# One copy of the neighbour lists with 36 slots a row, and 20 units of x normalized ahead of the others' statistics

## The chip, the cores and the metric

One core of a Trainium2 chip runs the whole program in one launch. The metric is the device time in microseconds, the median of several executions. The names of the engines in the profile are PE (TensorE), DVE (VectorE), ACT (ScalarE), POOL (GpSimd) and SP (SyncE, which here only issues DMA transfers).

## What is computed

`x` has 6250 nodes of 256 features; `src`, `dst` and `edge_type_11` have 106250 entries: 50000 random edges in both directions and one loop a node, sorted by `dst`. Cut to what matters:

```
xn = layernorm(x)
w = alpha[edge_type]
gnn = segment_sum(w * (xn @ W)[dst], src) + segment_sum(w * (xn @ W)[src], dst) + bias
q, k, v = heads(xn @ Wqkv);  q = softmax over features;  k = softmax over nodes
mix = layernorm_gamma(((k^T v) q) @ Wout)
x = x + gnn + mix
z = layernorm(x)
x = x + shared_mlp(z) + the two best of four expert MLPs of z, weighted by a softmax gate
```

The graph part needs for each node a weighted sum over its neighbours in both directions. As every edge stands in the list in both directions, the kernel goes over the sorted entries once, gathers the row of `src` for each, and must find the weight of the reverse entry too.

## The kernel before

**The table.** A DRAM tensor `table` has one row a node: 256 normalized features, and behind them the node's list, pairs of a key (source and destination packed) and a weight, `SLOTS` of them. A gather thus brings a neighbour's features and its list in one row of `ROW = D + 2 * SLOTS` floats. VectorE then looks in the list for the key of the reverse entry (`weigh`: compare, multiply by the weights, reduce), adds the two weights, and makes from them a one-hot matrix with which TensorE sums the gathered rows (`sums`). One `weigh` treats 7 gathers of 128 rows; there are 119.

**The lists.** In the preparation the sorted keys and weights stand in SBUF as `list_s`, 119 rows of 896 pairs (`NG`, `GE`). SP stores them to `list_dram`, then GpSimd gathers from there, for 49 blocks of 128 nodes, the pairs from each node's first one on (line 630), and SP puts these lists into the table (`store_lists`, in four pieces). Before, a gather could begin only at a row of `list_dram`, 48 pairs long. So the array was stored in four copies shifted by 12 pairs, and VectorE worked out copy and row from a node's start (`start_f`, `fix_f`, `twelfth`, `copy_i`). GpSimd waits on `e_st` for these stores.

**The normalization.** x comes in 5 chunks of 10 units (a unit is 125 nodes), two transfers a chunk. ScalarE takes mean and squares of units 0 to 19 (`squares`, semaphore `n_ssq`), VectorE the statistics of units 20 to 49 (`bn_stats`). VectorE makes all 50 units' deviations (`rsqrt`), signals `n_rstd`; ScalarE normalizes units 0 to 19 (`norm`), VectorE the others. SP stores the chunks into the table (`store_xn`). Then TensorE turns the units, ScalarE and VectorE copy the turned pairs in turn (`copy_turned`), TensorE makes the keys (`keys_t`), which ScalarE copies over x's place in SBUF once all stores of x have landed (`n_store`).

**Order.** Each engine has its own program, in written order, and waits on semaphores. The main loop counts steps. Every four steps stand for one `weigh` and 7 gathers; beside them, by tables of step numbers, run the keys' exponentials, the keys' product with x (25 loads `xn_in` of table rows, lines 547 and 1526), the queries, and the MLPs. GpSimd does nothing in this loop but the 831 gathers of line 650 into a ring of 28 slots; it may run two bodies of 14 ahead of the sums (`g_mm`). VectorE also makes 39 comparisons of keys with those k places on (`same`, k below `HALO`), which serve to find inputs that the fast way does not handle; for such inputs there is a slow path behind a flag.

## Time and profile before

| | us |
|---|---|
| median of 3 runs | 1303.41 |
| lowest and highest | 1300.93, 1305.61 |
| the profiled execution, its time | 1302.81 |
| its span, first to last instruction | 1301.1 |
| busy: PE, DVE, ACT, POOL | 999.1, 908.2, 399.6, 900.9 |

The profile is of one execution. Busy time is what an engine's instructions took, without the pauses between them; an arrow in its rows (`<-`) names what ended an idle stretch. "issue" stands for time in which the engine waited for nothing that the profile shows.

### The profile page before, as it was taken

The numbers are of one execution on the slowest core, as the hardware profiler recorded it, in microseconds if no ns is written. First come the engines' busy times: TensorE is split into PE (matmuls) and PEld (weight loads), VectorE is DVE, ScalarE is ACT, GpSimd is POOL, SyncE is SP. The second block draws the span as 40 slices with busy tenths as digits, with TensorE's granted clock in tenths as the row PEclk, the third lists the DMA queues.
The fourth block names the chain that finished last, engine by engine and source line by source line (L and its number), as shares of the span: only waits on it lengthen the run. The fifth ranks groups of instructions, "written<-read, shape, count | busy, mean of one in ns | idle before, by whom it ended". The sixth has DMA issues, their size and how long they took to land.

```text
span 1301.1 us, 17109 instructions
## 1 busy us (share of the span) xinstructions
PE 999.1 (77%) x5052; PEld 659.1 (51%) x5052; DVE 908.2 (70%) x2732; ACT 399.6 (31%) x1543; POOL 900.9 (69%) x900
## 2 busy tenths in 40 slices
PE   6047977864577988788888988887977788778777
PEld 3034455642355655555555655555655465455454
DVE  7464587369777787877777788777777786687721
ACT  6553261121223322333233322333231333222211
POOL 5475777667777777777777777777777777777200
PEclk9559998987788898899898988899978898888877
DMA  7876566665666666666666666666666666665310
GB/s 167 222 213 192 148 191 193 185 197 150 177 175 171 179 178 173 182 183 191 181 180 182 179 178 174 185 184 189 178 176 176 180 172 182 182 185 167 90 39 18
DMA packets 128227, 222.54 MB, mean 171 GB/s; under 512 B 26058, under 2 KB 86371, under 8 KB 128132
## 3 DMA queue, kind: packets, MB, share of 16 engines
q0 software_dynamic: 54752, 152.23, 42.0%
q1 hardware_dynamic: 73236, 69.18, 18.7%
q8 instruction: 42, 0.69, 0.2%
q14 instruction: 53, 0.43, 0.1%
q10 hardware_dynamic: 144, 0.01, 0.0%
HBM read 188.52 MB, written 32.82 MB: 170 GB/s over the span
## 4 chain that ended last, share of the span: by engine, by line
POOL 33%; PE 19%; DVE 16%; issue 15%; DMA 12%; ACT 3%; SPq 2%; DVEq 0%; ACTq 0%
POOL gath L650 33%; PE bank L1503 4%; PE bank L1482 3%; DMA gath<-table,cols 3%; DMA xn_in<-table 3%; DVE found L1105 2%; DMA agg_dram<-s_out 2%; PE bank L1455 2%; DMA base_dram<-region 2%; PE bank L1420 2%; DVE hot L1117 1%; DMA region<-base_dram 1%; DVE hot L1119 1%; DMA region<-in_x_dram 1%; PE bank L1631 1%
## 5 line engine op out<-in xcount | busy, mean ns | idle before, releaser
L650 POOL DMA_INDIRECT gath<-table,cols x831 | 836.5, 1007 | 269.7 <-issue 244.7
L1503 PE MATMUL bank<-gath,hot 128*64 128x256 f32 x1898 | 291.9, 459 | 167.2 <-DVE hot L1119 167.0
L1503 PEld LDWEIGHTS bank<-gath,hot 128*64 128x64 f32 x1898 | 149.7, 162 | 285.2 <-DVE hot L1119 194.1
L791 ACT ACTIVATE region<-bank,head 125x32 f32<-125x32 f32 x400 | 110.3, 345 | 4.7 <-DVE head L1201 4.7
L1103 DVE TENSOR_TENSOR match<-gath,rkey 128x336 f32<-128x336 f32 (+1 forms) x119 | 59.9, 504 | 67.3 <-DMA gath<-table,cols 65.7
L1105 DVE TENSOR_REDUCE found<-match 128x14 f32<-128x686 f32 (+1 forms) x119 | 103.1, 867 | 4.1
L791 ACT ACTIVATION_READ_ACCUMULATOR region<-bank,head 125x1 f32 x400 | 99.2, 266 | 0.0
L1631 PE MATMUL bank<-region 128*128 128x250 f32 x400 | 97.9, 389 | 0.0
L844 ACT ACTIVATE region<-bank,sb_s 128x250 f32<-128x250 f32 x24 | 11.3, 470 | 263.6 <-PE bank L1671 247.3
L1119 DVE TENSOR_TENSOR hot<-hot,wall 128x512 f32<-128x512 f32 (+1 forms) x120 | 83.3, 694 | 4.1
L1117 DVE TENSOR_TENSOR hot<-iota_w,rel 128x512 f32<-128x512 f32 (+1 forms) x120 | 82.9, 691 | 4.1
L1631 PEld LDWEIGHTS bank<-region 128*128 128x128 f32 x400 | 75.0, 196 | 17.3 <-issue 9.6
L1455 PE MATMUL bank<-ident,region 125*128 125x125 f32 x400 | 66.9, 301 | 12.0 <-issue 7.1
L1526 PE MATMUL bank<-ek,xn_in 125*128 125x256 f32 x200 | 55.6, 427 | 25.3 <-DMA xn_in<-table 23.0
L630 POOL DMA_INDIRECT gath<-list_dram,ek x49 | 47.7, 973 | 37.0 <-DMA list_dram<-gath 22.4
L1455 PEld LDWEIGHTS bank<-ident,region 125*128 125x128 f32 x400 | 48.4, 153 | 39.8 <-issue 36.2
L781 ACT COPY s_out<-bank 128x256 f32<-128x256 f32 (+1 forms) x60 | 24.2, 403 | 138.7 <-PE bank L1503 138.7
L1104 DVE TENSOR_TENSOR match<-match,gath 128x336 f32<-128x336 f32 (+1 forms) x119 | 60.9, 512 | 4.1
L1222 DVE TENSOR_REDUCE gh<-region 125x2 f32<-125x8 f32 x25 | 4.0, 160 | 84.1 <-ACT region L833 84.0
L804 ACT COPY region<-bank 128x500 f32<-128x500 f32 x25 | 14.4, 575 | 155.6 <-PE bank L1455 155.6
L1526 PEld LDWEIGHTS bank<-ek,xn_in 125*128 125x128 f32 x200 | 40.1, 210 | 38.0 <-issue 25.7
L1671 PE MATMUL bank<-region 128*125 128x256 f32 x192 | 54.2, 404 | 0.0
(255 smaller groups left out, 1713.1 us busy)
## 6 DMA issues: line engine op xcount, KB each, us to landing
gath<-table,cols POOLq DMA_INDIRECT x831
agg_dram<-s_out SPq DMA_DIRECT2D x119, 64.0 KB
xn_in<-table SPq DMA_DIRECT2D x25, 250.0 KB
region<-in_x_dram SPq DMA_DIRECT2D x25, 250.0 KB
region<-agg_dram SPq DMA_DIRECT2D x25, 250.0 KB
base_dram<-region SPq DMA_DIRECT2D x25, 250.0 KB
region<-base_dram SPq DMA_DIRECT2D x25, 250.0 KB
out_dram<-region SPq DMA_DIRECT2D x25, 250.0 KB
```

The costliest lines, as they stand in the source:

```text
L650: pool.indirect_dma_start(gath[:, BT * par + i], None, table[0:N, :], bass.IndirectOffsetOnAxis(ap=cols[:, b, i:i + 1], axis=0)).then_inc( ...
L791: last = act.activation(q_e[0:U, s, h * DH:(h + 1) * DH], bank[6][0:U, s * D + h * DH:s * D + (h + 1) * DH], ACT.Exp, bias=head[0:U, 0, i: ...
L1103: do(V.tensor_tensor(eq, rows[:, :, :, 0], mine.unsqueeze(2).to_broadcast([P, n_, SLOTS]), ALU.is_equal))
L1104: do(V.tensor_tensor(pr, eq, rows[:, :, :, 1], ALU.mult))
L1105: do(V.tensor_reduce(found[:, b:b + 2, c0:c1:by], match[:, :, 0:n_], AX.X, ALU.add))
L1117: do(V.tensor_tensor(to, iota64.unsqueeze(1).to_broadcast([P, count, WINDOW]), rel[:, b, sl].unsqueeze(2).to_broadcast([P, count, WINDOW]) ...
L1119: return V.tensor_tensor(to, to, wall[:, b, sl].unsqueeze(2).to_broadcast([P, count, WINDOW]), ALU.mult)
L1455: last = pe.transpose(to[:, o + k * k_step + s * U:o + k * k_step + s * U + U], tile(s, k), ident[0:U, 0:U])
L1503: last = M(bank[par][WINDOW * h:WINDOW * h + WINDOW, 0:D], hot[:, k % 4, i], gath[:, slot, 0:D], start=(s == (1 if b == h == 0 else 0)), s ...
L1526: last = M(bank[7][:, i * D:i * D + D], xn_in[0:U, n % 3, s, i * P:i * P + P], ek[0:U, n % 2, s], start=(n == 0 and s == 0 and i == 0), st ...
L1631: last_ = M(bank[banks(job)[3 + half]][:, (e % 2) * U2:(e % 2) * U2 + U2], ew1_s[:, k, e], z_t[:, k], start=(k == 0), stop=(k == K2 - 1))
L1671: last_ = M(to, own_e2t[:, q, c], ew3_s[:, q], start=False, stop=(q == NE // 2 - 1))
```

## The change

`SLOTS` goes from 48 to 36, as does `HALO` from 40. `list_dram` is one array of pairs, stored once by two transfers, and a list gather may begin at any pair; the fillings, the shifted copies and six of VectorE's seven index operations go. A table row has 328 floats instead of 352. VectorE makes the deviations of units 0 to 19 as soon as it has the statistics of unit 25 and ScalarE its squares, and those of units 20 to 49 at the old place. ScalarE normalizes 0 to 19 on the first signal, copies the key columns, and normalizes 20 to 29 on the second; VectorE is left with 30 to 49. SP stores chunks 0 and 1 ahead of the first piece of lists, then 2, 3, 4.

```diff
--- before.py
+++ after.py
@@ -64,28 +64,26 @@
     LT = -(-LAST // P)
     assert NG % 2 == 1 and NG < P and LT < GT and GE < 1 << POS_BITS
     WINDOW = 64
-    SLOTS, SHIFT = 48, 12
-    COPIES = SLOTS // SHIFT
-    HALO = 40
+    SLOTS = HALO = 36
     GC = NG + 1
     ROW = D + 2 * SLOTS
     BT = 2 * GT
     STEPS = 8
     TOTAL = STEPS * (BODIES - 1) + LT + 1
     NB = -(-N // P)
-    LROWS = -(-(NG * GE + SLOTS) // SLOTS)
     SEGS, ROUNDS = 2, 4
     SEG, CAP = GE // SEGS, 8 * ROUNDS
     LEFT = 8
     QUARTS = [0, 16, 32, 44, NB]
     PADS = NG * GE - E
-    assert PADS >= SLOTS + SHIFT and COPIES == 4 and 1 << 4 == 2 * LEFT
+    assert PADS >= SLOTS and 1 << 4 == 2 * LEFT
     SLACK = 46
     RATE = (N * GE) / float(E)
     CHUNK = 10
     CHUNKS = UNITS // CHUNK
     ACT_STAT = 2 * CHUNK
-    ACT_NORM = 2 * CHUNK
+    ACT_NORM = 3 * CHUNK
+    EARLY = ACT_STAT + CHUNK // 2
     QUADS = -(-PAIRS // 2)
     ACT_REL = 7
     MCOLS = 8 + HALO
@@ -166,7 +164,7 @@
         ctx.enter_context(nc.allow_non_contiguous_dma(reason="bias columns of a few hundred elements"))
 
         table = nc.dram_tensor("table", (NB * P, ROW), F32).ap()
-        list_dram = nc.dram_tensor("list_dram", (COPIES * LROWS, 2 * SLOTS), F32).ap()
+        list_dram = nc.dram_tensor("list_dram", (NG * GE, 2), F32).ap()
         agg_dram = nc.dram_tensor("agg_dram", (N + P, D), F32).ap()
         base_dram = nc.dram_tensor("base_dram", (N, D), F32).ap()
 
@@ -343,10 +341,6 @@
         one_c = small(SA * 8).rearrange("p (s c) -> p s c", c=8)
         one_b = low2[:, 0:SA * NB].rearrange("p (s b) -> p s b", b=NB)
         spot = low2[:, SA * NB:SA * NB + SA * P].rearrange("p (s a c r) -> p s a c r", s=SEGS, a=3, c=8)
-        start_f = small(NB)
-        fix_f = small(NB)
-        twelfth = small(NB).bitcast(I32)
-        copy_i = small(NB).bitcast(I32)
         index = small(NB).bitcast(I32)
         ctx_t = low2[:, 0:K2 * P].rearrange("p (k n) -> p k n", k=K2)
         lnbuf = found[:].rearrange("p b t -> p (b t)")[:, 0:6 * UNITS].rearrange("p (i u) -> p i u", i=6)
@@ -443,26 +437,11 @@
                 load_x(c)
 
 
-            sp.wait_ge(s_const, 2)
-            for j in range(COPIES):
-                rest = 2 * (LROWS * SLOTS - NG * GE + j * SHIFT)
-                sp.dma_start(bass.AP(tensor=list_dram.tensor, offset=2 * (j + 1) * LROWS * SLOTS - rest,
-                                     ap=[[rest, 1], [1, rest]]), iota_c[0:1, 0:rest]).then_inc(e_st, 16)
             sp.wait_ge(e_w, 2)
             sp.wait_ge(e_lkey, 1)
-            for j in range(COPIES):
-                for p0, p1 in ((0, 112), (112, NG)):
-                    at_ = (j * LROWS * SLOTS - j * SHIFT + p0 * GE) * 2
-                    if p0 == 0 and j:
-                        skip = j * SHIFT
-                        sp.dma_start(bass.AP(tensor=list_dram.tensor, offset=at_ + 2 * skip,
-                                             ap=[[2 * GE, 1], [1, 2 * (GE - skip)]]),
-                                     list_s[0:1, skip:GE]).then_inc(e_st, 16)
-                        p0, p1, at_ = 1, 113, at_ + 2 * GE
-                    elif j:
-                        p0, at_ = 113, at_ + 2 * GE
-                    sp.dma_start(bass.AP(tensor=list_dram.tensor, offset=at_, ap=[[2 * GE, p1 - p0], [1, 2 * GE]]),
-                                 list_s[p0:p1]).then_inc(e_st, 16)
+            for p0, p1 in ((0, 112), (112, NG)):
+                sp.dma_start(bass.AP(tensor=list_dram.tensor, offset=2 * GE * p0, ap=[[2 * GE, p1 - p0], [1, 2 * GE]]),
+                             list_s[p0:p1]).then_inc(e_st, 16)
             for c in range(3, CHUNKS):
                 load_x(c)
             sp.dma_start(wqkv_s[:], wqkv.rearrange("(k p) n -> p k n", p=P)).then_inc(s_wq, 16)
@@ -482,8 +461,10 @@
                 b0, b1 = QUARTS[q], QUARTS[q + 1]
                 sp.wait_ge(i_list[q], 16 * (b1 - b0))
                 sp.dma_start(lt[:, b0:b1, D:ROW], lists[:, b0:b1]).then_inc(i_lst, 16)
+            store_xn(0)
+            store_xn(1)
             store_lists(0)
-            for c in (0, 2, 3, 1, 4):
+            for c in (2, 3, 4):
                 store_xn(c)
             store_lists(1)
             store_lists(2)
@@ -624,7 +605,7 @@
                                pattern=[[1, NE], [-1, NE]], channel_multiplier=0).then_inc(s_const, 1)
 
             pool.wait_ge(i_index, 1)
-            pool.wait_ge(e_st, 16 * (4 * COPIES - 1))
+            pool.wait_ge(e_st, 32)
             for b in range(NB):
                 quart = sum(b >= q for q in QUARTS[1:])
                 pool.indirect_dma_start(lists[:, b], None, list_dram[:, :],
@@ -719,7 +700,7 @@
                 act.activation(x_all[0:U, u], x_all[0:U, u], ACT.Identity, bias=lnbuf[0:U, 5, u:u + 1],
                                scale=lnbuf[0:U, 4, u:u + 1]).then_inc(n_xa, 1)
             act.wait_ge(n_rstd, 1)
-            for u in range(ACT_NORM):
+            for u in range(ACT_STAT):
                 norm(u)
 
 
@@ -731,6 +712,10 @@
                 last.then_inc(t_ca, 1)
             for n, (to, o, b0) in enumerate(((rkey, 0, 5), (wfw, 0, 3), (rel, 1, 5))):
                 act.wait_ge(t_turn, n + 2)
+                if n == 1:
+                    act.wait_ge(n_rstd, 2)
+                    for u in range(ACT_STAT, ACT_NORM):
+                        norm(u)
                 by_tile(to, o, b0, 4, 0)
                 by_tile(to, o, b0 + 1, 3, 4)
             edge = bank[7][:, 0:GC].rearrange("p (b h) -> p b h", h=2)
@@ -979,13 +964,7 @@
             t.mark(V.tensor_copy(r0_f[0:GC, 0:1], dst_s[0:GC, 0:1]))
             do(V.tensor_scalar(r0_f[0:GC, 1:2], dst_s[0:GC, GE:GE + 1], float(N - 1), None, ALU.min))
             dve.wait_ge(i_start, 1)
-            do(V.tensor_scalar(start_f, bank[2][:, 0:NB], 0.0, float(NG * GE - SLOTS - SHIFT), ALU.max, ALU.min))
-            do(V.tensor_scalar(twelfth, start_f, 1.0 / SHIFT, -0.5 + 0.5 / SHIFT, ALU.mult, ALU.add))
-            do(V.scalar_tensor_tensor(fix_f, twelfth, -float(SHIFT), start_f, ALU.mult, ALU.add))
-            do(V.scalar_tensor_tensor(twelfth, fix_f, float(SHIFT) - 0.5, twelfth, ALU.is_gt, ALU.add))
-            t.mark(V.tensor_scalar(copy_i, twelfth, COPIES - 1, None, ALU.bitwise_and))
-            do(V.tensor_scalar(twelfth, twelfth, 2, None, ALU.logical_shift_right))
-            V.scalar_tensor_tensor(index, copy_i, float(LROWS), twelfth, ALU.mult, ALU.add).then_inc(i_index, 1)
+            V.tensor_scalar(index, bank[2][:, 0:NB], 0.0, float(NG * GE - SLOTS), ALU.max, ALU.min).then_inc(i_index, 1)
             t.mark(V.tensor_scalar(rel_g[0:GC, 0:GE], dst_s[0:GC, 0:GE], r0_f[0:GC, 0:1], None, ALU.subtract))
             t.mark(V.tensor_scalar(rel_g[0:GC, GE:GE + P], dst_s[0:GC, GE - P:GE], r0_f[0:GC, 1:2], None, ALU.subtract))
             t.mark(V.tensor_copy(srcf[0:GC], src_s[0:GC, 0:GE]))
@@ -996,10 +975,28 @@
             V.tensor_scalar(r0_f[0:GC, 0:1], r0_f[0:GC, 0:1], float(N - 1), None, ALU.min).then_inc(t_in, 1)
 
 
+            mean, var, rs, nmr, dif = (lnbuf[0:U, i] for i in (1, 2, 4, 5, 3))
+
+            def rsqrt(y, a, v):
+                do(V.tensor_scalar(y.bitcast(I32), v.bitcast(I32), 1, None, ALU.logical_shift_right))
+                do(V.tensor_scalar(y.bitcast(I32), y.bitcast(I32), -1.0, float(0x5F3759DF), ALU.mult, ALU.add))
+                for _ in range(3):
+                    do(V.tensor_tensor(a, y, y, ALU.mult))
+                    do(V.scalar_tensor_tensor(a, a, -0.5, v, ALU.mult, ALU.mult))
+                    do(V.scalar_tensor_tensor(y, a, 1.5, y, ALU.add, ALU.mult))
+
+            def deviations(of):
+                do(V.tensor_scalar(var[:, of], var[:, of], 1.0 / D, EPS, ALU.mult, ALU.add))
+                rsqrt(rs[:, of], newton[0:U, of], var[:, of])
+                V.tensor_tensor(nmr[:, of], mean[:, of], rs[:, of], ALU.mult).then_inc(n_rstd, 1)
             for c in range(ACT_STAT // CHUNK, CHUNKS):
                 dve.wait_ge(s_x[c], 32)
                 for u in range(CHUNK * c, CHUNK * c + CHUNK):
                     t.mark(V.bn_stats(stat_all[0:U, u - ACT_STAT], x_all[0:U, u]))
+                    if u == EARLY:
+                        dve.wait_ge(n_ssq, ACT_STAT)
+                        t.settle()
+                        deviations(slice(0, ACT_STAT))
             t.settle()
 
             def unsorted():
@@ -1008,7 +1005,6 @@
                                           accum_out=viol[0:NG, 0:1]))
                 do(V.scalar_tensor_tensor(v, dst_s[0:NG, HALO:GE + HALO], 0.0, dst_s[0:NG, 0:GE], ALU.add, ALU.is_equal,
                                           accum_out=viol[0:NG, 4:5]))
-            dve.wait_ge(n_ssq, ACT_STAT)
             unsorted()
 
 
@@ -1022,25 +1018,14 @@
 
             own = slice(ACT_STAT, UNITS)
             st = stat_all[0:U]
-            mean, var, rs, nmr, dif = (lnbuf[0:U, i] for i in (1, 2, 4, 5, 3))
             t.mark(V.tensor_tensor(dif[:, own], st[:, :, 1], st[:, :, 4], ALU.subtract))
             t.mark(V.tensor_tensor(mean[:, own], st[:, :, 1], st[:, :, 4], ALU.add))
             do(V.tensor_tensor(var[:, own], st[:, :, 2], st[:, :, 5], ALU.add))
             t.mark(V.tensor_scalar(mean[:, own], mean[:, own], -0.5, None, ALU.mult))
             do(V.scalar_tensor_tensor(dif[:, own], dif[:, own], 0.25 * D, dif[:, own], ALU.mult, ALU.mult))
             do(V.tensor_tensor(var[:, own], var[:, own], dif[:, own], ALU.add))
-            do(V.tensor_scalar(var, var, 1.0 / D, EPS, ALU.mult, ALU.add))
-
-            def rsqrt(y, a, v):
-                do(V.tensor_scalar(y.bitcast(I32), v.bitcast(I32), 1, None, ALU.logical_shift_right))
-                do(V.tensor_scalar(y.bitcast(I32), y.bitcast(I32), -1.0, float(0x5F3759DF), ALU.mult, ALU.add))
-                for _ in range(3):
-                    do(V.tensor_tensor(a, y, y, ALU.mult))
-                    do(V.scalar_tensor_tensor(a, a, -0.5, v, ALU.mult, ALU.mult))
-                    do(V.scalar_tensor_tensor(y, a, 1.5, y, ALU.add, ALU.mult))
-            rsqrt(rs, newton[0:U], var)
-            V.tensor_tensor(nmr, mean, rs, ALU.mult).then_inc(n_rstd, 1)
-            dve.wait_ge(n_rstd, 1)
+            deviations(own)
+            dve.wait_ge(n_rstd, 2)
             for u in range(ACT_NORM, UNITS):
                 V.tensor_scalar(x_all[0:U, u], x_all[0:U, u], mean[:, u:u + 1], rs[:, u:u + 1], ALU.add,
                                 ALU.mult).then_inc(n_xv, 1)
```

SP's queue, from the lists' stores to x's. `list_dram<-gath` are stores of lists, `region<-in_x_dram` loads of x, `table<-gath` list pieces, `table<-region` stores of normalized x. Before, from the last stores of lists on:

```order
L458 DMA list_dram<-gath 1x1720
L464 DMA list_dram<-gath 112x1792
L464 DMA list_dram<-gath 6x1792
L440 DMA region<-in_x_dram 112x10x256
L440 DMA region<-in_x_dram 13x10x256
L440 DMA region<-in_x_dram 112x10x256
L440 DMA region<-in_x_dram 13x10x256
L468 DMA wqkv_s<-in_L_mix_Wqkv_dram 128x2x768
L484 DMA table<-gath 128x16x96
L477 DMA table<-region 112x10x256
L477 DMA table<-region 13x10x256
```

And now, from the last load of x's first three chunks on:

```order
L434 DMA region<-in_x_dram 13x10x256
L443 DMA list_dram<-gath 112x1792
L443 DMA list_dram<-gath 7x1792
L434 DMA region<-in_x_dram 112x10x256
L434 DMA region<-in_x_dram 13x10x256
L434 DMA region<-in_x_dram 112x10x256
L434 DMA region<-in_x_dram 13x10x256
L447 DMA wqkv_s<-in_L_mix_Wqkv_dram 128x2x768
L456 DMA table<-region 112x10x256
L456 DMA table<-region 13x10x256
L456 DMA table<-region 112x10x256
L456 DMA table<-region 13x10x256
L463 DMA table<-gath 128x16x72
```

Two stores of lists are left of eleven, and the stores of x's chunks 0 and 1 (four transfers) have moved ahead of the first piece of lists.

VectorE, the statistics of x (`s_out` holds them, `found` the deviations). Before, behind the last edge column:

```order
L996 TENSOR_SCALAR r_f<-r_f 120x1
L1002 BN_STATS s_out<-region 125x6 x30
L1007 SCALAR_TENSOR_TENSOR turned,viol<-gath 119x896
L1009 SCALAR_TENSOR_TENSOR turned,viol<-gath 119x896
L1020 TENSOR_SCALAR cols<-bank 128x4x60 x2
L1020 TENSOR_SCALAR cols<-bank 128x3x60 x2
```

And now:

```order
L975 TENSOR_SCALAR r_f<-r_f 120x1
L995 BN_STATS s_out<-region 125x6 x6
L989 TENSOR_SCALAR found<-found 125x20
L981 TENSOR_SCALAR found<-found 125x20
...
L986 SCALAR_TENSOR_TENSOR found<-newton,found 125x20
L991 TENSOR_TENSOR found<-found 125x20
L995 BN_STATS s_out<-region 125x6 x24
```

After 6 of its 30 statistics it works on the deviations of 20 units (13 operations, of which the first two and, behind the gap, the last two stand here), and only then does the other 24.

ScalarE, normalizing (`region<-region,found`) and the copies of edge columns. Before, from the last square on:

```order
L710 ACTIVATE wall,found<-region,found 125x256 x10
L719 ACTIVATE region<-region,found 125x256 x20
L730 COPY rkey<-bank 128x4x60 x2
L730 COPY rkey<-bank 128x3x60 x2
L730 COPY wfw<-bank 128x4x60 x2
L730 COPY wfw<-bank 128x3x60 x2
L730 COPY rel<-bank 128x4x60 x2
```

And now, from the first copy of the key columns on, which the same 20 units precede:

```order
L700 ACTIVATE region<-region,found 125x256 x20
L711 COPY rkey<-bank 128x4x60 x2
L711 COPY rkey<-bank 128x3x60 x2
L700 ACTIVATE region<-region,found 125x256 x10
L711 COPY wfw<-bank 128x4x60 x2
L711 COPY wfw<-bank 128x3x60 x2
L711 COPY rel<-bank 128x4x60 x2
L711 COPY rel<-bank 128x3x60 x2
```

Ten units have come in between the key columns and the weight columns.

## Rows read from the trace of the kernel before

**Rows 1.** The page: span, busy time by engine, costliest line.
```profile
span 1301.1 us, 17109 instructions
...
PE 999.1 (77%) x5052; PEld 659.1 (51%) x5052; DVE 908.2 (70%) x2732; ACT 399.6 (31%) x1543; POOL 900.9 (69%) x900
...
L650 POOL DMA_INDIRECT gath<-table,cols x831 | 836.5, 1007 | 269.7 <-issue 244.7
```

**Rows 2.** Line 650's query: ns min/median/max, first and last start in us.
```profile
L650 POOL DMA_INDIRECT gath<-table,cols x831: 940/946/1832, 115.8 to 1213.5; - x167
```

**Rows 3.** GpSimd's timeline, preparation: start, us, instruction, idle before.
```profile
45.91 1.18 POOL L630 DMA_INDIRECT gath<-list_dram,ek  x1 [22.42 <-DMA list_dram<-gath]
...
107.24 0.94 POOL L630 DMA_INDIRECT gath<-list_dram,ek  x1 [0.30 <-issue]
115.83 0.94 POOL L650 DMA_INDIRECT gath<-table,cols  x1 [7.65 <-DMA table<-gath]
```

**Rows 4.** GpSimd's timeline around its two stops.
```profile
248.05 0.94 POOL L650 DMA_INDIRECT gath<-table,cols  x1 [5.18 <-PE bank L1503]
...
269.77 0.94 POOL L650 DMA_INDIRECT gath<-table,cols  x1 [4.58 <-PE bank L1503]
```

**Rows 5.** Waits from 165 to 275: us in total, times, longest.
```profile
PE bank L1526 <- DMA xn_in<-table: 20.9, 15, 4.1
...
POOL gath L650 <- PE bank L1503: 9.8, 2, 5.2
```

**Rows 6.** SP's queue, timeline of the preparation.
```profile
31.04 0.67 SPq L464 DMA_DIRECT2D list_dram<-gath  x2
...
39.08 1.51 SPq L464 DMA_DIRECT2D list_dram<-gath  x2
...
76.47 24.27 SPq L477 DMA_DIRECT2D table<-region  x10
100.79 12.20 SPq L484 DMA_DIRECT2D table<-gath  x3
```

**Rows 7.** VectorE's timeline, last statistics, deviations, normalizing.
```profile
60.09 3.37 DVE L1002 BATCH_NORM_STATS2 s_out<-region 125x6 f32<-125x256 f32 x10 [4.06 <-DMA region<-in_x_dram]
...
71.12 0.21 DVE L1042 TENSOR_TENSOR found<-found 125x50 f32<-125x50 f32 x1
71.37 9.78 DVE L1045 TENSOR_SCALAR region<-region,found 125x256 f32<-125x256 f32 x30
```

**Rows 8.** ScalarE's timeline, squares to the first turned copy.
```profile
49.52 0.19 ACT L710 ACTIVATION_READ_ACCUMULATOR wall<-region,found 125x1 f32 x1
71.42 9.94 ACT L719 ACTIVATE region<-region,found 125x256 f32<-125x256 f32 x20 [21.71 <-DVE found L1042]
81.27 1.56 ACT L730 COPY rkey<-bank 128x240 f32<-128x240 f32 x4
...
84.98 1.58 ACT L730 COPY rel<-bank 128x240 f32<-128x240 f32 x4 [0.70 <-PE bank L1439]
...
86.56 0.61 ACT L742 COPY turned<-bank 128x500 f32<-128x500 f32 x1
```

**Rows 9.** The chain that ended last, stretch 0 to 330.
```profile
104.91 20.14 PE bank L1482 x48
```

**Rows 10.** VectorE's timeline, first and last matching.
```profile
127.73 0.51 DVE L1103 TENSOR_TENSOR match<-gath,rkey 128x336 f32<-128x336 f32 x1
...
128.82 0.87 DVE L1105 TENSOR_REDUCE found<-match 128x14 f32<-128x686 f32 x1
...
1218.39 0.41 DVE L1103 TENSOR_TENSOR match<-gath,rkey 128x240 f32<-128x240 f32 x1
...
1219.28 0.67 DVE L1105 TENSOR_REDUCE found<-match 128x10 f32<-128x490 f32 x1
```

**Rows 11.** Windows: busy us (instructions) by engine, clock, DMA share, GB/s.
```profile
116.00:165.00 49.00, 38.96 (x124) 18.21 (x122) 29.34 (x67) 11.37 (x21) 37.41 (x39) 0.93 0.57 153
...
275.00:600.00 325.00, 248.04 (x1320) 162.54 (x1321) 252.73 (x759) 93.95 (x449) 250.28 (x246) 0.87 0.62 178
```

## The prediction

> **What bounds the kernel now.** Read the page's head and its costliest line first. The span is 1301.1 us, and one line of GpSimd, the 831 gathers of table rows, holds 836.5 us of it with 269.7 us idle ahead of it, 244.7 of which is "issue" [rows 1, 2]. So GpSimd emits a gather, pauses 0.30 us, and emits the next (median 0.946 us each), from 115.8 to 1213.5 with hardly a break. This pace does not look like one of bytes: the gathers of 384-byte lists take 0.94 us too, where those of 1408-byte rows take 0.946 [rows 2, 3]. From the first gather of table rows to the last, 1098 us pass; 831 times 0.946 + 0.305 is 1039.6; about 50 us are gathers that took longer than the median, and about 9 are two real waits, 5.18 us at 248.05 and 4.58 us at 269.77, less the usual pause in each [rows 4]. Both are for TensorE's sums [rows 4, 5]. Before 115.8 lies the preparation, behind 1214.4 a tail of 86.7 us.
>
> The reader should therefore look at three places: what lets the first gather start (the preparation), what stops the gathers later (the two waits), and what stretches single gathers (the 50 us).
>
> **The preparation, by its two chains.** GpSimd's chain: the lists are written to DRAM by SP from 31.04 on, eleven transfers; GpSimd waits for them 22.42 us, until 45.91, and issues 49 list gathers, the last at 107.24; then it waits for the last pieces of lists to be put into the table and starts at 115.83 [rows 3, 6]. From the last list gather's issue to the first table gather are 8.6 us. The other chain: VectorE cannot finish the statistics before the last chunk of x has come (it starts on it at 60.09), has the deviations at 71.33, ScalarE then normalizes 20 units in 9.94 us, copies the turned columns, and makes its first copy of turned x at 86.56 [rows 7, 8]. TensorE's turning and the first keys follow; the first 24 key blocks end at 125.05 [rows 9], and VectorE matches the first lists at 127.73, without having waited for their gathers [rows 10].
>
> **The change part by part.** *One copy of the lists.* SP's queue loses 4 filling transfers and 9 of the 11 stores; about 0.85 MB are left of 3.3. The two stores need some 1 us to issue. Their landing is not in the trace; I bound it: the old last store was issued at 40.59 and GpSimd went on at 45.91, 5.3 us later, with 3 MB ahead of it in the queues. At the rate of the later stores of x (6.4 MB in 24.27 us, 264 GB/s [rows 6]) 0.85 MB take 3.2 us, and with 2 us for the way to the semaphore it is 36.5; the bounds are 34 and 40. GpSimd's list gathers thus begin 9.4 us sooner (6 to 12), end 9.4 sooner at about 98.8, and with the same 8.6 us behind them the first table gather comes at 106.4. This needs every store of x to be done by then, below. The six index operations taken from VectorE are worth nothing by themselves: they end before the stores land. Cover gone, they would be 1.3 us.
>
> *Early statistics.* The last two chunks of x are now issued 8 us sooner and have 2.5 MB less ahead of them, so they land near 42 and 47, and no wait for x is left on VectorE. Instead it waits in the middle of chunk 2 for ScalarE's squares, which end at 49.71 [rows 8]. What is queued behind that wait: the other 24 statistics and all that follows. It then does 13 small operations on 20 columns, 0.24 us apart (the last row of that kind takes 0.21 us [rows 7]), 3.1 us, to 52.9; 24 statistics at 0.337 us, to 61.0. Before, they ended at 63.46. So this is 2.5 us sooner in spite of the block put in between. The same work as before then brings the second signal at 68.8 instead of 71.3.
>
> *ScalarE.* Its 20 units run from 53 to 63, under VectorE's statistics: free. The key columns are copied next (1.5 us), free too. At 68.8 it has 10 units left, 5.0 us, then two groups of copies, 1.5 and 1.6 us [rows 8]: 77.0. Before it was 86.56. The gain of 9.6 us is 2.5 from VectorE, 5.0 from the units moved, and the rest from the key copies and TensorE's turning behind them, which lay between the groups. VectorE's share falls from 30 units to 20, 6.5 us [rows 7], to 75.3, so it is ready for its own turned copies.
>
> *Order of the stores.* Two chunks go out at 58 and 63, ahead of the first piece of lists (ready near 61, nobody waits for it). Chunk 2 waits for ScalarE until 73.8; three chunks at 4.85 us each end at 88.4 and land by 92. Key copies, which overwrite x, can start at 96 without the small wait they have now, and list piece 3 is ready at 103. So the stores are covered by GpSimd's list gathers; without that cover each chunk would cost 4.85 us.
>
> Both chains move by nearly the same, 9.4 and 9.6 us. I carry 9.6, for the reason in the next part.
>
> *36 slots.* Of matching, two operations go from 336 to 252 elements and one reduction from 686 to 518. The rows of both widths, 0.51 and 0.41 us for 336 and 240, 0.87 and 0.67 for 686 and 490 [rows 10], give 0.42 and 0.70. That is 0.09 + 0.09 + 0.17 = 0.35 us a matching, 119 times 41.6 us of VectorE, and four checks of equal neighbours less (some 1.1 us each). Nearly all of it becomes idle time, since VectorE waits for gathers. It counts twice early, where VectorE and TensorE lead (0.7 us), and about once at the end (0.4 us).
>
> *Gathers and DMA.* A row is 1312 bytes, not 1408. GpSimd's 0.946 us don't see it, so nothing is counted for the pace. The DMA engines are 0.62 busy in the steady part [rows 11], which covers it both ways.
>
> *Stretched gathers.* They come with a busy VectorE: a gather averaged 0.96 us (37.41/39) with VectorE 60% busy, and 1.02 (250.28/246) with 78% [rows 11]. VectorE loses about 46 of its 908 us [rows 1], 5.1%; of 50 us that is 2.5, and 2.2 of it falls behind 269. The bounds are 0 and 6. I take 2.2. The Trainium skill, "SBUF — State Buffer", section "Who interferes with whom", says that a VectorE operation with one SBUF input outside the two-port modes leaves GpSimd alone, and one with two inputs holds up a GpSimd instruction that reads SBUF. By it only the matching's two-input operations and the checks count, 26 us of some 390 by my sum over such lines, and the term would be near 3.4 us rather than 2.5; which kinds stretch a gather, these rows don't tell.
>
> *Who leads until 270.* GpSimd may run two bodies ahead of the sums. It stood still at 248 and 269 because TensorE was late, and TensorE was late through the loads of normalized x for the keys' product: 20.9 us of its waits between 165 and 275 are for these [rows 5]. So up to 270 it is TensorE's chain that decides, and GpSimd's own start may slip by up to 9 us there without cost, once the first gathers are in time. TensorE's chain starts 9.6 + 0.7 us sooner. Whether its 110 us stretch becomes shorter is unknown: fewer bytes of gathers compete, but rows start elsewhere. I take 1 us off, and keep -8 (all the waiting gone) and +5 as its bounds.
>
> **Sum.** 9.6 + 0.7 + 1.0 + 2.2 + 0.4 = 13.9 us off the profiled execution's 1302.8, which is 1288.9. The median of the three times shown is 1303.4, only 0.6 above, so that would be 1289.5 by it; I write 1289. About 0.3%, 3.9 us, is what a measurement of this kernel can tell from no change.
>
> **Rivals.** *The waits at 248 and 269 vanish.* If the loads meet less traffic, GpSimd loses its two stops, 9.2 us, and its start decides: 9.4 + 9.2 + 2.5 + 0.4 = 21.5, 1281. For it: the loads are late by up to 4 us each. Against: their order on SP, behind stores of sums that wait for each other, is the same. 0.12.
>
> *The load stretch takes some back.* It gets 3 to 5 us longer and nothing is gained from stretched gathers: 1292 to 1296. The Trainium skill, "DMA: Bandwidth & Descriptors", section "How a descriptor splits into AXI transactions", has reads begin at 256-byte borders. Rows of 1408 bytes begin 0 or 128 bytes behind one, rows of 1312 at any multiple of 32. By that rule 1024 bytes cost 35.5 beats instead of 34 and a gathered row 44.5 instead of 46; no row of this trace shows it. 0.18.
>
> *The preparation moves by half.* The lists land at 40 or the three late chunks go out at 170 GB/s instead of 264, so the key copies wait until 99: 3 to 6 us lost, 1292 to 1295. 0.08, in the same band.
>
> *The DMA engines become the bound: slower.* Rows that begin at odd multiples of 32 bytes make each gathered row cost more engine time. With 0.62 busy, the gathers' pace holds until DMA time grows 1.6-fold; at 1.7-fold a gather costs 1.39 us instead of 1.32, 831 of them 58 us, less 14: 1347. For it: nothing in this kernel is placed so, thus no row excludes it. Against: a factor of that size for 32 bytes. 0.05.
>
> *The change doesn't do what it says.* If a node had more than 36 edges, the careful path would run, far beyond 2000 us. Counting the reference's destinations gives at most 35. Or the first part hides behind something unseen and the time stays within 0.3%: 0.04.
>
> **Chances.** The forecast itself (1284 to 1291) 0.53, vanished waits 0.12, the two partial cases 0.26, unchanged 0.04, slower 0.05. Of the partial ones some 0.03 end within 0.3% of before. So faster 0.88, same 0.07, slower 0.05. The range takes the first three groups: from 1280, a little under the fastest case, to 1297, above the partial ones; 0.1 to 0.15 is left out.
>
> **What would show it.** First list gather at 36 to 38, first table gather at 105 to 108, nothing but the last list piece ahead of it; ScalarE's first ten normalized units by 58, its first copy of turned x at 77; VectorE without a wait for x, but idle until 49.7; first matching near 118; 0.42 and 0.70 us in matching; gathers still 0.946 in the median; last gather near 1200. Wrong would be: a median over 0.96, a stop of GpSimd for gathers' space after 300, a first keys copy that waits for stores, or a stretch to the last load (277 now) that ends later than 268.

## The result, and the profile after

| | before | after |
|---|---|---|
| median, us | 1306.59 | 22718.18 |
| lowest and highest, six times each | 1300.93, 1313.76 | 22710.4, 22727.01 |

The changed kernel takes 17.42 times as long, with an interval of 17.376 to 17.469. (Of the later executions of the kernel before, two of 1316.3 and 1318.0 us ran in a slower state, at a granted clock of 0.86, and are left out of every comparison below.) The output is the same, and the time is not that of the gathers. The page of the changed kernel says where it went: busy times, the engines' share of the chain, and the costliest lines (busy us, mean ns of one, idle time before).

```profile
span 22716.8 us, 125207 instructions
...
PE 5652.7 (25%) x15502; PEld 2913.6 (13%) x15502; DVE 6606.0 (29%) x33989; ACT 564.4 (2%) x1953; POOL 6455.4 (28%) x10980
...
issue 70%; POOL 20%; PE 5%; DVE 2%; DMA 1%; POOLq 1%; ACT 1%; SPq 0%; DVEq 0%; ACTq 0%
...
L1736 PE MATMUL bank<-gath 128*128 128x256 f32 x3360 | 2043.3, 712 | 4003.8 <-DMA gath<-table,gath 4003.8
L655 POOL DMA_INDIRECT agg_dram<-gath x1680 | 2661.3, 1584 | 657.2 <-issue 657.2
...
L648 POOL DMA_INDIRECT gath<-table,gath x1680 | 1666.7, 992 | 508.4 <-issue 508.4
```

Look at the counts before the times. Lines 648 and 655 ran 1680 times each, and the kernel before has neither in its profile: GpSimd had 900 instructions [rows 1] and has 10,980. 1680 is 60 bodies of 14 columns, twice: the slow path behind the flag makes one round for each column and direction. No engine is busy for more than 29%, and 70% of the chain is "issue": a serial loop, each step of which waits for the last. VectorE's timeline shows where it sets in (start, us, instruction), then GpSimd's:

```profile
1274.93 0.69 DVE L1246 TENSOR_TENSOR region<-bank,region 125x512 f32<-125x512 f32 x1 [8.27 <-PE bank L1656]
1275.78 0.48 DVE L1326 MEMSET region<- 125x512 f32 x1 [0.15 <-issue]
```

```profile
1190.77 0.95 POOL L631 DMA_INDIRECT gath<-table,cols  x1 [0.30 <-issue]
1335.79 0.18 POOL L644 TENSOR_TENSOR gh_p<-ones 1x1 f32<-1x1 f32 x1 [144.07 <-DMA agg_dram<-region]
```

Line 1246 writes the last result of the fast way, at 1274.9 us. The memset of line 1326 is the first instruction under the flag. The fast way had thus done everything, some 20 us sooner than before (where the same operation stands at 1295.3), and then the kernel began again the slow way.

The fast part of this same trace answers to the rows of before: the gathers' line ([rows 2]), the preparation on GpSimd ([rows 3]), SP's queue ([rows 6]), VectorE ([rows 7, 10]) and ScalarE ([rows 8]).

```profile
L631 POOL DMA_INDIRECT gath<-table,cols x831: 940/946/1842, 102.3 to 1190.8; - x167
```

```profile
36.07 1.23 POOL L611 DMA_INDIRECT gath<-list_dram,ek  x1 [12.61 <-DMA list_dram<-gath]
...
96.85 0.94 POOL L611 DMA_INDIRECT gath<-list_dram,ek  x1 [0.30 <-issue]
...
102.27 0.94 POOL L631 DMA_INDIRECT gath<-table,cols  x1 [4.48 <-DMA table<-gath]
...
251.13 0.94 POOL L631 DMA_INDIRECT gath<-table,cols  x1 [2.11 <-PE bank L1488]
```

```profile
56.78 5.88 SPq L456 DMA_DIRECT2D table<-region  x4
62.70 1.42 SPq L463 DMA_DIRECT2D table<-gath  x1
72.31 11.58 SPq L456 DMA_DIRECT2D table<-region  x6
85.24 14.37 SPq L463 DMA_DIRECT2D table<-gath  x3
```

```profile
51.55 7.93 DVE L995 BATCH_NORM_STATS2 s_out<-region 125x6 f32<-125x256 f32 x24
...
67.20 6.71 DVE L1030 TENSOR_SCALAR region<-region,found 125x256 f32<-125x256 f32 x20
...
116.26 0.42 DVE L1088 TENSOR_TENSOR match<-gath,rkey 128x252 f32<-128x252 f32 x1
...
117.17 0.69 DVE L1090 TENSOR_REDUCE found<-match 128x14 f32<-128x518 f32 x1
```

```profile
51.73 9.94 ACT L700 ACTIVATE region<-region,found 125x256 f32<-125x256 f32 x20 [2.86 <-DVE found L991]
...
67.26 5.02 ACT L700 ACTIVATE region<-region,found 125x256 f32<-125x256 f32 x10 [4.13 <-DVE found L991]
...
75.21 0.61 ACT L727 COPY turned<-bank 128x500 f32<-128x500 f32 x1
```

Two questions follow: why the flag is set, and what the fast part is worth once it isn't.

### The profile page after: what moved, and what is told of

Same layout as the page of the kernel before. It is cut to its first block, busy times and chain, and to the rows that moved or that the text cites. A ratio compares the mean times of both kernels' runs of the same rounds, so it can differ in the third digit from the quotient of the medians.

```text
span 22716.8 us, 125207 instructions
## 1 busy us (share of the span) xinstructions
PE 5652.7 (25%) x15502; PEld 2913.6 (13%) x15502; DVE 6606.0 (29%) x33989; ACT 564.4 (2%) x1953; POOL 6455.4 (28%) x10980
## 3 DMA queue, kind: packets, MB, share of 16 engines
q0 software_dynamic: 364016, 643.97, 15.2%
## 4 chain that ended last, share of the span: by engine, by line
issue 70%; POOL 20%; PE 5%; DVE 2%; DMA 1%; POOLq 1%; ACT 1%; SPq 0%; DVEq 0%; ACTq 0%
POOL gath L648 7%; POOL agg_dram L655 6%; POOL gh_p L651 1%; POOL gh_p L644 1%; POOL gath L631 1%; POOL gh_p L654 1%; POOL gh_p L647 1%; DMA region<-agg_dram 1%; PE bank L1616 1%; PE bank L1600 1%; PE bank L1656 0%; PE bank L1578 0%; PE bank L1488 0%; PE bank L1440 0%; POOLq L640 0%
## 5 line engine op out<-in xcount | busy, mean ns | idle before, releaser
L1731 PE MATMUL bank<-ident,gath 128*1 128x128 f32 x1680 | 625.5, 372 | 11660.0 <-DVE gath L1361 11660.0
L1736 PE MATMUL bank<-gath 128*128 128x256 f32 x3360 | 2043.3, 712 | 4003.8 <-DMA gath<-table,gath 4003.8
L655 POOL DMA_INDIRECT agg_dram<-gath x1680 | 2661.3, 1584 | 657.2 <-issue 657.2
L651 POOL TENSOR_TENSOR gh_p<-ones 1x1 f32<-1x1 f32 x1680 | 307.3, 183 | 6955.0 <-DVE gath L1377 6955.0
L644 POOL TENSOR_TENSOR gh_p<-ones 1x1 f32<-1x1 f32 x1680 | 307.2, 183 | 6429.2 <-DVE gath L1361 6285.1
L648 POOL DMA_INDIRECT gath<-table,gath x1680 | 1666.7, 992 | 508.4 <-issue 508.4
L1375 DVE COPY gath<-bank 128x256 f32<-128x256 f32 x1680 | 713.5, 425 | 3515.6 <-PE bank L1736 3515.6
L1733 PE MATMUL bank<-gath,ones 1*128 1x128 f32 x3360 | 1326.6, 496 | 624.6 <-DVE gath L1363 624.6
L1736 PEld LDWEIGHTS bank<-gath 128*128 128x128 f32 x3360 | 842.3, 311 | 4490.4 <-DVE gath L1371 4350.1
L1365 DVE TENSOR_SCALAR gath<-bank,gath 128x128 f32<-128x128 f32 x1680 | 688.1, 410 | 1485.6 <-PE bank L1733 1485.6
L1733 PEld LDWEIGHTS bank<-gath,ones 1*128 1x128 f32 x3360 | 831.6, 305 | 1116.7 <-DVE gath L1363 1116.7
L631 POOL DMA_INDIRECT gath<-table,cols x831 | 834.8, 1005 | 259.1 <-issue 247.1
L654 POOL TENSOR_TENSOR gh_p<-ones 1x1 f32<-1x1 f32 x1680 | 307.4, 183 | 131.7
L647 POOL TENSOR_TENSOR gh_p<-ones 1x1 f32<-1x1 f32 x1680 | 307.3, 183 | 131.6
```

Source lines behind the costliest of these rows:

```text
L631: pool.indirect_dma_start(gath[:, BT * par + i], None, table[0:N, :], bass.IndirectOffsetOnAxis(ap=cols[:, b, i:i + 1], axis=0)).then_inc( ...
L647: pool.tensor_tensor(gh_p[0:1, 1:2], ones[0:1, 0:1], ones[0:1, 0:1], ALU.add)
L648: pool.indirect_dma_start(g_row, None, table[0:N, :], bass.IndirectOffsetOnAxis(ap=idx[:, 0:1], axis=0)).then_inc(y_in, 16)
L651: pool.tensor_tensor(gh_p[0:1, 2:3], ones[0:1, 0:1], ones[0:1, 0:1], ALU.add).then_inc(y_po, 1)
L654: pool.tensor_tensor(gh_p[0:1, 3:4], ones[0:1, 0:1], ones[0:1, 0:1], ALU.add)
L655: pool.indirect_dma_start(agg_dram[:, :], bass.IndirectOffsetOnAxis(ap=idx[:, 1:2], axis=0), s_add, None, compute_op=ALU.add).then_inc(y_a ...
```

## Why the flag was set

The verdict at the end compares a count of matches (every entry against the entries of the list in which its reverse should stand) with what the entries should give, which for this input is 106,610. VectorE finds the nodes' first entries by giving every entry an "order value": minus 1024 times the next entry's node, minus its own position, plus 8,388,608 where a node ends. Ends come out large and positive, others negative, and line 926 of the changed kernel (941 before) takes as ends those with a value `>= 0`. The entry at position 0 of row 0 belongs to node 0, as does the next one: its value is -(0 x 1024) - 0 = 0. It is no end, and passes. In the input, 28 nodes end in the first half of row 0, so it takes the place of the 29th and adds 0 + 1 to the start of node 29, whose own start, 460, comes from the other half. The sum is 461. Before, a start was rounded down to a multiple of 12, and 460 and 461 both give 456. The changed kernel takes it as it is, the list of node 29 lacks its first entry (the one from node 6093), one match is missing, and the flag is set. That much is worked out from the code and the input; the chip decides between it and two rivals, a list too narrow somewhere and lists spoilt by the new row size or the new order of stores.

**One start put right.** The start of node 29 alone is lowered by one.

```diff
-            V.tensor_scalar(index, bank[2][:, 0:NB], 0.0, float(NG * GE - SLOTS), ALU.max, ALU.min)
+            ...  (three operations: newton is 1 at node 29's place, else 0)
+            do(V.tensor_tensor(newton[:, 0:NB], bank[2][:, 0:NB], newton[:, 0:NB], ALU.subtract))
+            V.tensor_scalar(index, newton[:, 0:NB], 0.0, float(NG * GE - SLOTS), ALU.max, ALU.min)
```

> The changed kernel, with the start of one node's list, node 29's, lowered by one entry ahead of the gathers (four small VectorE operations more); all else as in the changed kernel. Start theory: worked out from the reference's inputs, the entry at position 0 of row 0 has the order value -(0 x 1024) - 0 = 0 and passes the test for an end, >= 0, though no node ends there; it moves the start of node 29 from 460 to 461, so its list misses one edge, 106,609 edges are matched where 106,610 are expected, and the flag opens the careful path. Then one start put right is enough: 1278 to 1286 us. Width theory (some node's list needs more than 36 entries, or an entry is lost at the end of many lists): one start changes nothing, 22,700 us again. Store theory (rows of 1312 bytes or the stores' new order leave wrong lists in the table): also 22,700 us.

Measured: 1278.4 us, one time. One entry of one list out of 6250 was 21.4 ms.

**The comparison put right.**

```diff
-            t.mark(V.tensor_scalar(valid[0:NG], top[0:NG], 0.0, None, ALU.is_ge))
+            t.mark(V.tensor_scalar(valid[0:NG], top[0:NG], 0.0, None, ALU.is_gt))
```

> The changed kernel with one comparison altered: an order value counts as a node's end where it is above 0, no longer where it is at least 0. Start theory: the flag stays 0, and the time is that of the fast part of the changed kernel's trace, whose last result operation of VectorE ends at 1275.6 us where it ended at 1296.0 before: 1304 - 20.4 = 1283, with 1278 to 1286 as its range. Width and store theories: 22,700 us. For the size of the gain: the prediction's sum would give 1289, the rival in which GpSimd's two stops at 248 and 269 us vanish 1281.

Measured: 1282.85 us median, 1273.55 to 1288.96, ratio 0.9808 (0.9758 to 0.9858). The start theory holds, the rivals fall: nothing of list width, row size or stores is altered here. This version is faster than the kernel before, by 1.4 to 1.9% in three sets of runs (the other two are below), with each interval below 1.

**Rows of the old size, comparison as it was.**

```diff
-    ROW = D + 2 * SLOTS
+    LIST = 48
+    ROW = D + 2 * LIST
```

Not shown here: the lists are gathered and stored `LIST` entries wide, and VectorE still compares the first 36.

> The changed kernel, comparison not altered, but the lists are gathered, stored and gathered again 48 entries wide (rows of 1408 bytes as before the change), of which the first 36 are compared. Start theory: the list of node 29 still begins one entry late, so the careful path runs: 22,700 us. Store theory: if rows of 1312 bytes were at fault, these rows cure it: about 1290 us. Width theory: the comparison still sees 36, 22,700 us.

Measured: 22818.6 us, one time. The size of a row isn't the cause.

**The slow path forced in the kernel before.** It expects one match more than there are.

```diff
-                do(V.tensor_scalar(f[:, 6:7], f[:, 6:7], 2.0, float(E - 2 * PADS * (HALO - 1)), ALU.mult, ALU.add))
+                do(V.tensor_scalar(f[:, 6:7], f[:, 6:7], 2.0, float(E - 2 * PADS * (HALO - 1) + 1), ALU.mult, ALU.add))
```

> The kernel before, with the expected number of matched edges raised by one (106,611), so that its verdict must open the careful path though nothing is wrong. If the changed kernel's time is only that path, this one takes 1304 us for its fast part and the same 21,440 us behind it as the changed kernel has (22,718 - 1280): 22,730 to 22,760 us. If the change itself made anything slow (the row width, the lists in the table), the careful path here is shorter or longer by hundreds of us.

Measured: 22816.3 us, one time. So the whole step is the slow path's, but it is not the same to the microsecond: with 1408-byte rows, here and in the run above, it takes 98 and 100 us more than the 22718 of the changed kernel, of which the fast part explains only 23 and 8. I expected 12 to 42. Its page says where the rest is; compare TensorE's idle time before the sums, 4003.8 us in the changed kernel:

```profile
L1751 PE MATMUL bank<-gath 128*128 128x256 f32 x3360 | 2042.8, 711 | 4076.9 <-DMA gath<-table,gath 4076.9
L674 POOL DMA_INDIRECT agg_dram<-gath x1680 | 2661.3, 1584 | 657.6 <-issue 657.6
...
L667 POOL DMA_INDIRECT gath<-table,gath x1680 | 1666.5, 992 | 508.6 <-issue 508.6
```

GpSimd's lines are alike to 0.4 us. The wait for the landing is 73 us longer over 1680 gathers, 0.044 us each, and in the run above it is 4076.5 us, the same again: the wider row shows where a gather is waited for, not where it is issued. Of the 100 us of the run above, some 19 stay unexplained.

**The comparison alone, in the kernel before.** Line 941 edited as above.

> The kernel before with the comparison altered to above 0 and nothing else. Start theory: there the wrong start, 461, and the right one, 460, both round down to 456, so nothing is gained or lost: 1301 to 1308, ratio 0.997 to 1.003. If the altered comparison itself gave part of the gain, it would be below 0.997.

Measured: 1302.07 us, 1297.7 to 1306.63, ratio 0.9971 (0.9945 to 0.9998). No instruction is added or goes. The ratio lies on the edge of what was expected, with its interval just under 1. In its trace the preparation is quicker than in [rows 3] (first table gather at 114.2 us instead of 115.8), which the edit cannot have done; with the slow path forced, where the fast part isn't touched at all, it is 112.8. I read the gap to the kernel before as what a set of runs leaves open, 3 to 4 us, and hold no difference below that for shown.

## Where the 23 us of the fast part come from

The kernel before took 1306.0 us on average in the last set of runs, the corrected kernel 1283.1 over its sixteen executions. All these kernels have the comparison above 0, but for the one of the normalization alone, which needs none since it still rounds.

**The corrected kernel, timed again.**

> The changed kernel with the comparison altered to above 0, timed again in more rounds, for the others of this set to stand beside: 1280 to 1285 us (four times before lay from 1273.6 to 1289.0).

> The changed kernel with the comparison altered, a third time, as the anchor of this set: 1284 us, 1281 to 1287, ratio to before 0.983 to 0.986.

**The list part alone.** The 36-slot single copy in the kernel before, with its normalization (`ACT_NORM = 2 * CHUNK`, one signal, stores in the order 0, 2, 3, 1, 4 behind the first list piece).

> The kernel before with the change's list part alone, the comparison altered to above 0: lists stored once, 36 entries, rows of 1312 bytes; x is normalized as before, 20 units by ScalarE after all the statistics, and stored as before. By the prediction's sum the list part has the matching (-1.1), the stretched gathers (-2.2) and the list gathers' earlier start, which the old normalization then hides in part (the first table gather waits for the stores of x, some 111 us instead of 106): 1304 - 1.1 - 2.2 - 1 - 4 = 1296. If the vanished stops of GpSimd (17.4 us before, 7.6 after) come from the narrower rows and the shorter matching, 1287 to 1290; if they come from the earlier front, 1296.

**The normalization part alone.** Four copies of 48-entry lists, and the change's `ACT_NORM`, `EARLY`, `deviations` and order of stores.

> The kernel before with the change's normalization part alone: 20 units normalized and stored ahead of the statistics of the others, 30 by ScalarE; lists in four copies of 48 entries, as before. The list gathers still begin at 45.9 us and end at 107.2, so the first table gather stays at about 115: 1301 to 1304. Rival: the stores of x, no longer in its way, free the DMA queues for the list gathers and the load stretch, and it takes 1 to 3 us off by itself: 1299.

**The bytes undone.** The edit of `ROW` shown above, on top of the corrected kernel; VectorE still compares 36.

> The changed kernel, comparison altered, with lists of 48 entries gathered, stored and gathered again (rows of 1408 bytes instead of 1312), of which 36 are compared: the bytes of the change undone, the rest kept. If the bytes give the stretched gathers' 2.2 us and the load stretch's 1 us, this takes 3 us more than the kernel with 1312 bytes (about 1285); if GpSimd's stops at 248 and 269 us vanished because the load stretch carries fewer bytes, they come back here, 8 to 10 us more (1290 to 1293); if bytes do nothing, the same as it within 0.3%.

> The same with rows of 1408 bytes, 36 entries compared. The first time it was 0.9908 of the kernel before where the 1312-byte rows had 0.986, a difference about as wide as the intervals. If the bytes are worth 4 to 5 us: 1288 to 1291, with stops of GpSimd of more than 6 us between 220 and 275 us, as in its first trace (2.9 and 4.9). If that was chance: 1284 to 1286, and stops as short as with 1312 bytes (0 to 5 us in all).

**The width undone.**

```diff
-    SLOTS = HALO = 36
+    SLOTS, HALO = 48, 40
```

> The changed kernel, comparison altered, with 48 entries a node everywhere (rows of 1408 bytes, 48 entries compared, the check for a full list at 40 as before): one copy and the early normalization alone remain of the change. By the prediction's 0.35 us for each matching operation, of which only the first and the last lie on the path, 1.1 us more than the kernel of 1408-byte rows with 36 compared: 1289 to 1292. If VectorE's shorter matching frees GpSimd in the middle of the kernel, 3 us or more above it: over 1292. Either way under 1295, since the earlier front (103.4 us for the first table gather where it was 115.8) is kept.

Measured, with four figures from each trace: the start of the first table gather, the time from the first to the last load of normalized x on SP's queue (the load stretch), the busy time of the 831 gathers, and the start of the last one. A ratio is to the kernel before as it was timed in the same set, whose medians were 1304.2, 1305.2 and 1306.8 us.

| kernel | times, us (n) | ratio to before | first gather | load stretch | gathers busy | last gather |
|---|---|---|---|---|---|---|
| before (the profile above) | 1303.4 (3) | 1 | 115.8 | 112.4 | 836.5 | 1213.5 |
| before, slow path forced, its fast part | | | 112.8 | 112.9 | 840.3 | 1213.4 |
| before, above 0 | 1302.1 (12) | 0.9971 | 114.2 | 112.5 | 843.4 | 1213.0 |
| normalization alone | 1303.1 (12) | 0.9988 (0.9960 to 1.0016) | 111.2 | 112.0 | 846.5 | 1212.2 |
| 48 entries, one copy | 1295.1 (8) | 0.9916 (0.9880 to 0.9951) | 103.1 | 113.0 | 842.7 | 1203.6 |
| 36 compared, 1408 bytes | 1289.4 (6) | 0.9908 (0.9874 to 0.9943) | 103.4 | 111.3 | 834.7 | 1198.0 |
| again | 1293.0 (6) | 0.9894 (0.9857 to 0.9930) | 102.9 | 112.4 | 839.4 | 1201.0 |
| the same, comparison not corrected, its fast part | | | 103.7 | 112.7 | 835.4 | 1197.8 |
| list part alone | 1283.1 (6) | 0.9864 (0.9828 to 0.9900) | 104.1 | 104.0 | 835.7 | 1191.7 |
| corrected, 1312 bytes | 1282.9 (4) | 0.9808 (0.9758 to 0.9858) | 102.6 | 106.7 | 836.6 | 1194.0 |
| again | 1284.6 (6) | 0.9860 (0.9820 to 0.9900) | 103.7 | 109.9 | 837.1 | 1197.8 |
| a third time | 1282.2 (6) | 0.9825 (0.9784 to 0.9866) | 102.8 | 107.4 | 835.1 | 1194.3 |
| one start put right | 1278.4 (1) | | 103.4 | 103.3 | 837.4 | 1192.7 |
| changed kernel, its fast part | | | 102.3 | 107.3 | 834.8 | 1190.8 |

Read down the columns. *The first gather* falls from 111 to 116 into 102 to 104 wherever there is one copy of the lists, with or without the early normalization. *The load stretch* takes 111.3 to 113.0 us in the eight traces with 1408-byte rows and 103.3 to 109.9 in the six with 1312: the groups don't overlap, and where 36 are compared with either row the means, 112.1 and 106.4, lie 5.7 us apart. It isn't the clock: TensorE's granted clock from 116 to 275 us is 0.89 to 0.94 with the wider rows and 0.89 to 0.91 with the narrower. *The gathers' busy time* averages 841.9 us in the five traces that compare 48, 836.5 in the three that compare 36 at the old bytes, and 836.1 in the six with both narrower; the first two groups overlap.

In times, the corrected kernel averages 1283.1 us (16 single ones), the 1408-byte one 1291.0 (12), the 48-entry one 1295.0 (8), the kernel before 1306.0 (the 19 of the last set) and, with the comparison above 0, 1301.7 (12 of that set). The steps between them, with intervals from the scatter of the times:

- *The narrower rows* are worth 7.9 us (4.9 to 10.9; 5.5 and 9.7 in the two sets where both were timed).
- *The narrower comparison*, with four neighbour checks less, is worth 4.0 (0.5 to 7.5), but 2.6 plus or minus 4.1 within its own set, so it is less sure.
- *The single copy*, with the early normalization beside it, is worth 11.0 (7.4 to 14.6) against the kernel before, and 6.7 (3.4 to 9.9) against the one with the comparison above 0.
- *The early normalization* adds nothing to the list part (1283.6 without it, 0.5 us plus or minus 3.6). Alone, its 1.1 us against the 15 of its set (1304.2) are below what I hold for shown, though its first gather comes 1.6 to 4.6 us sooner.

The sum is 22.9, or 18.6 by the second figure for the single copy. The start of the last gather scatters less and gives the same picture: on average 5.4 us for the rows, 4.7 for the comparison (a single trace with 48 entries) and 9.7 for the single copy.

Three of these expectations missed in the time. The list part alone was put at 1296, or at 1287 to 1290 by the other reading, and took 1283.1; the width undone was to stay under 1295 and took 1295.1; the second 1408-byte run was put at 1288 to 1291 and took 1293.0. The normalization alone was to leave the first table gather at about 115, and it came at 111.2.

How the rows' width reaches the end can be followed in part in two traces, the corrected kernel's third and the 1408-byte one's second. First SP's first and last load of x:

```profile
144.80 1.05 SPq L528 DMA_DIRECT2D xn_in<-table  x2
...
252.21 0.47 SPq L528 DMA_DIRECT2D xn_in<-table  x1
```

```profile
144.67 1.05 SPq L529 DMA_DIRECT2D xn_in<-table  x2
...
257.02 0.47 SPq L529 DMA_DIRECT2D xn_in<-table  x1
```

Then the waits from 116 to 275 (us in total, times, longest), which answer to [rows 5]:

```profile
PE bank L1511 <- DMA xn_in<-table: 14.5, 6, 3.5
...
POOL gath L631 <- PE bank L1488: 5.3, 3, 3.1
```

```profile
PE bank L1512 <- DMA xn_in<-table: 19.3, 12, 4.0
...
POOL gath L632 <- PE bank L1489: 8.7, 6, 4.8
```

Both begin the stretch at the same time. With the narrower rows TensorE waits 4.8 us less for the loads and ends the stretch 4.8 us sooner, and GpSimd, held two bodies ahead of TensorE's sums, stops 3.4 us less. That is not all of this pair's difference. Their spans lie 13.4 us apart (1280.9 and 1294.3), their last gathers 6.7; the other 6.7 lie behind the last gather, where these kernels take 84 to 93 us whatever their rows (93.2 in the corrected kernel's first trace).

The loads themselves are the same transfers of 1024 bytes a row; what got smaller is the traffic of gathers beside them. It did so in two ways. Here are the packets, megabytes and share of the DMA engines' time of GpSimd's queue over the whole span, in the same two traces, first with 1312-byte rows, then with 1408:

```profile
q0 software_dynamic: 41456, 141.42, 40.3%
```

```profile
q0 software_dynamic: 54752, 152.23, 42.8%
```

The bytes fall by 7.1%, the packets by 13,296, which is 16 for each of the 831 gathers: about 48 each where there were 64 (from 116 to 275 us, 5,497 packets for 115 gathers and 7,237 for 114). With the slow path's 1680 gathers beside them it is 16 fewer for each again (364,016 packets against 404,192). No run changes the packets without the bytes, or where the rows begin without both. The engines' time on this queue falls by 6.4% on average (share times span, five traces with 1312-byte rows against six), which is nearer to the bytes. So the narrower rows are shown to be the cause; whether by their bytes, their packets or where they begin is not.

## Why the prediction was wrong, step by step

**The step that failed** is the rival "the change doesn't do what it says", 0.04 with one condition: a node of more than 36 entries. Counting gave 35, and I took the careful path as excluded. That a list is wide enough is half of what the fast way needs; the other half is that it begins where it should. Before, a start could be too late by anything that the rounding down to 12 took back, and 48 entries for at most 35 left room for it: an error of one in a start was not seen. The change takes that slack away, and I listed `fix_f` and `twelfth` only as six operations worth 1.3 us. I never put the first entries of the input through the comparison `>= 0`. The miss, 22718 against 1289, is this; the rest of the sum was off by 6 us, the other way. The range, 1280 to 1297, and all three chances had the wrong event in them.

**The rest of the sum** can be weighed on the corrected kernel, 1283.1 us on average against the forecast of 1289. Most of its readings stood up. One gain was credited to the wrong part of the change, and sizes were off.

*The preparation*, 9.4 to 9.6 us. Expected: list gathers from 36.5, table gathers from 106.4, statistics to 61.0, ScalarE's first turned copy at 77.0. The fast part has 36.1, 102.3, 59.5 and 75.2. The list gathers' start was right; what was off is the 8.6 us that I carried over from the last list gather to the first table gather. They became 5.4. With the normalization as it was it is 7.4 (96.8 to 104.1), so the early normalization with its order of stores gives some 2 us of the 3.2; but time and gathers' end are the same without it. So the first table gather moves by 13.6 against [rows 3], and the other chain, the key copies, by 11.5: 93.4 for the blocks that stood at 104.9 [rows 9]. Part of that is the trace of [rows 3] itself: in the two others of the kernel before, the first table gather stands at 114.2 and 112.8, and these blocks at 102.2 and 103.2. In the chain of the changed kernel's fast part:

```profile
93.44 20.14 PE bank L1467 x48
```

The second chain's gain was credited to the wrong part. I saw that x's last chunks would land sooner, but made the 9.6 us out of 2.5 for VectorE's reordered statistics and 5.0 for the ten units moved, that is, mostly out of the early normalization. Here is the list part alone, without either (VectorE's last statistics, then ScalarE's normalizing and first turned copy):

```profile
41.65 3.37 DVE L974 BATCH_NORM_STATS2 s_out<-region 125x6 f32<-125x256 f32 x10 [3.82 <-DMA region<-in_x_dram]
48.31 3.36 DVE L974 BATCH_NORM_STATS2 s_out<-region 125x6 f32<-125x256 f32 x10 [3.29 <-DMA region<-in_x_dram]
```

```profile
59.69 9.94 ACT L697 ACTIVATE region<-region,found 125x256 f32<-125x256 f32 x20 [10.59 <-DVE found L1014]
...
74.84 0.61 ACT L720 COPY turned<-bank 128x500 f32<-128x500 f32 x1
```

It has its first turned copy at 74.8, no later than the whole change (75.2). With nine stores and the fillings gone, x's last chunks land sooner: the last statistics start at 48.3 and not at 60.1 [rows 7], and all behind them moves by as much. The size in the sum was about right, its cause was not: beside the single copy, the early normalization gives nothing.

*Matching*: 0.42 us for an operation, as forecast, and 0.69 for a reduction instead of 0.70. First matching at 116.3 instead of "near 118".

*Who leads until 270*: the loads' term, 1.0 us, is the one mis-sized most. Measured: 5.7 us in the stretch, of the 7.9 us that the narrower rows are worth. The -8 that I kept as its bound was nearer. "The waits at 248 and 269 vanish", at 0.12 and 1281 us, came nearest: 9.8 us of stops in [rows 4] became 0 to 6.0 in the six traces of 1312-byte rows. It is near by its number more than by its sum, for traces with 1408-byte rows have 2.8 to 9.8 us of them. The argument against it, that the loads' order on SP stays the same, is true, but it is not what made them late. The rule quoted for the opposite rival, from the Trainium skill, "DMA: Bandwidth & Descriptors", section "How a descriptor splits into AXI transactions", prices the 1024-byte part of a row higher and the gathered row lower. The stretch got shorter by 5.7 us, so here the lighter gathers outweigh where rows begin; no run separates the two.

*Stretched gathers*: 2.2 us forecast. The busy time of the gathers is 5.4 us less on average where 36 are compared at equal bytes, but the groups overlap (836.5 to 846.5 and 834.7 to 839.4), and [rows 2]'s trace is the low one of its kind, so against it alone the gain is 2 us at most. In the time 4.0 us (0.5 to 7.5) go with the narrower comparison. So the term is not refuted, and lies below the upper bound I gave, 6.

*DMA as bound, slower*: didn't occur; gathers have 0.946 us in the median with either row, as the pace argument said.

## What to carry to other kernels

A kernel with a fast way and a guarded slow one has a cliff that no profile of the fast way shows; where a change removes rounding, padding or spare slots, put the real input through every comparison that the slack used to cover, edge values (position 0, equality with 0) first. In a profile, counts tell such a step at once: instructions that had not run before, and a chain that is mostly "issue". And an experiment that restores one number (one start) or turns the guard on by itself can settle in one run whether a large loss is the change's work or the guard's.

## What the runs showed of the hardware

The 96 bytes taken from each gathered row leave GpSimd's median at 0.946 us, with the DMA engines 0.62 busy from 275 to 600 us before and 0.59 to 0.60 after. The same cut takes a gather's packets from 64 to 48. The narrower rows still give 5.7 us in a stretch of 112 in which TensorE waits for loads on another queue, and 0.044 us in each landing of the slow path. So in this kernel, with a DMA share of 0.6, the rows' width cost nothing in the pace of the gathers, and showed only where a landing was waited for.
